# Two groups of stores moved from SyncE's DMA queue: contract's to ScalarE's, expand's sum to GpSimd's

## The chip, the cores and the metric

The kernel runs on one core of a Trainium2 chip, and nothing else uses that core. The metric is the time of one execution on the device in microseconds; smaller is better. A core has five engines, each with its own instruction stream: TensorE (PE), VectorE (DVE), ScalarE (ACT), GpSimd (POOL) and SyncE (SP). They meet only through semaphores. Transfers between the memory of the chip (HBM) and the core's on-chip memory are issued by SP, ACT or POOL and carried out by 16 DMA engines.

## The reference

The input `x` is 2 x 96 x 256 x 256 in float32. There are two layers, each with a group normalisation ahead of it and a residual sum behind it:

```python
x = x + L0(gn(x))     # window attention, then a two-layer MLP with a 5x5 depthwise convolution
x = x + L1(gn(x))     # clustering of points around four centres per 32 x 32 block
# inside L0, after attention has been put together again as x2 (batch, pixels, 96):
y   = gelu(layernorm(tok2) @ fc1_w + fc1_b)               # 96 -> 192 channels
dw  = gelu(depthwise_5x5(y) + dw_b)
tok2 = (y + dw) @ fc2_w + fc2_b + tok2                    # 192 -> 96 channels
```

## The kernel before

The kernel is one program of stages, each a block of its own, with a barrier between one and the next: stats (group statistics of `x`), norm1, attend (the window attention), expand, conv, contract, affine (statistics for the second layer) and cluster. What one stage leaves for the next goes through HBM tensors. The change touches expand and contract.

**Expand** takes 64 steps of four image rows, for both batches (2048 pixels of 96 channels a step). It loads `x` into `xin` (L950) and the attention's result into `ain` (L951), 768 KB each. DVE makes `tin`, the normalised `x` plus the attention's result (L1100). GpSimd adds `xin` and `tin` to `ut`, the residual sum that contract will need (L974). PE, ACT and DVE take the layer norm of `tin` and the first matrix product with its GELU, into `hida` and `hidb`. All these tiles have two buffers (U = 2).

SyncE issues every transfer of the stage, in an order written out by hand. In turn t it waits until DVE and GpSimd are done with step t, loads step t+2, waits for GpSimd's sum of step t and stores `ut` to the HBM tensor `summed` (L954), then waits for ACT's last GELU of step t-1 and stores `hida` (L959) and the two halves of `hidb` (L962) to `hidden`. In 8 of the 64 steps the rows belong to two strips of the convolution, and those stores are issued twice. GpSimd's own stream has only its addition; ahead of it, it waits for `tin`, and for the store of step t-2 to have landed, since that frees the buffer of `ut`.

**Contract** takes 64 steps too. Each loads 2 x 768 KB of the hidden sum into `zin` (L1304) and 768 KB of `summed` into `uin` (L1307), with four buffers each (U = 4). ACT adds a bias to `uin` in place, in two instructions (L1338). PE multiplies `zin` with the second weight matrix in eight matrix products into four PSUM banks (L1326). DVE adds PSUM and `uin` to `out` in four instructions (L1355) and takes statistics of `out` in four more (L1361). `out` is stored to the HBM tensor `x1` (L1313; the trace shows that tensor as `x`), 768 KB a step.

Here too SyncE issues all transfers. In turn t it waits until DVE is done with step t, issues the three loads of step t+4 into the freed buffers, and then the store of step t-1, whose wait is for DVE's step t-1. DVE may write step t only when ACT has shifted `uin` of step t, PE has its product, and the store of step t-4 has landed.

ACT's stream in contract is a loop of shifts that waits for nothing but the loads; its `pipeline` helper runs most of it as a hardware loop. The helper `after(engine, semaphore, per, t, k)` is a wait until a semaphore has counted t x per + k. `pieces(t)` lists a step's row ranges: one for all steps but the last, which has two.

Of the kernel before, what the change touches and what calls it, by code (L numbers as in the profile page):

```python
# [21 lines left out]
ACT = mybir.ActivationFunctionType  # L22
AX = mybir.AxisListType

B, C, H, W = 2, 96, 256, 256
# [59 lines left out]
def stack_count(t, m, unroll):  # L85

    return (t - m + unroll) // unroll


def after(eng, s, per, t, k=0):  # L90

    v = t * per + k
    if not isinstance(v, int) or v > 0:
        eng.wait_ge(s, v)


def pipeline(eng, n, unroll, ahead, behind, step, peel=1, tail=0):

    first, start = -ahead, max(behind, peel)
    loops = (n - max(ahead, tail) - start) // unroll

    def some(t):
        step(t, t % unroll, lambda k: 0 <= k < n)

    for t in range(first, start):
        some(t)
    if loops:
        with eng.Fori(0, loops) as i:  # L110
            for k in range(unroll):
                step(i * unroll + (start + k), (start + k) % unroll, lambda p: True)
    for t in range(start + loops * unroll, n + behind):
        some(t)


def column(ap):

    return ap.rearrange("(c o) -> c o", o=1)
# [758 lines left out]
def stage_expand(nc, e):  # L878


    U = 2
    NT = 4
    RW = 4
    HB = RW * W
    N = B * HB
    CH = H // RW
# [5 lines left out]
    with ExitStack() as ctx:  # L892
        def sb(name, shape, dt=F32):
            return ctx.enter_context(nc.sbuf_tensor(f"ex_{name}", shape, dt))

        def sem(name):
            return ctx.enter_context(nc.semaphore(f"ex_{name}"))

        xin, ain, tin, ut = (sb(n, [C, U, N]) for n in ("xin", "ain", "tin", "ut"))
# [9 lines left out]
        bias = sb("bias", [P, 2])  # L909
# [6 lines left out]
        loaded = [sem(f"loaded{m}") for m in range(U)]  # L916
        stored = [sem(f"stored{m}") for m in range(U)]
        u_out = [sem(f"u_out{m}") for m in range(U)]
        summed, joined, centred, squared, varied, logged, inverted, spread, normed, h_mm, h_act = (
            sem(n) for n in ("summed", "joined", "centred", "squared", "varied", "logged", "inverted", "spread", "normed", "h_mm", "h_act"))  # L920
        a = e.aps
        x4, a4, u4 = (v.rearrange("b c n -> c b n") for v in (e.x, e.attn, e.u))
# [4 lines left out]
        def places(t):  # L927

            k, r = divmod(RW * t, SR)
            return [(k, r)] * (k < NS) + [(k - 1, r + SR)] * (r + SR < RS and k > 0)  # L930

        def issued(m, t):

            return 16 * sum(3 * len(places(q)) for q in range(m, t, U))

        @block.sync
        def _(sp):
            for d, s in ((w1[:], a["L0_conv_fc1_w"]), (vecs[:, 0:1], column(a["L0_conv_norm2_w"])),
                         (vecs[:, 1:2], column(a["L0_conv_norm2_b"])), (fb[:, 0:1], column(a["L0_conv_fc1_b"][0:MA])),
                         (fb[0:MB, 1:2], column(a["L0_conv_fc1_b"][MA:MLP])), (fb[MB:P, 1:2], column(a["L0_conv_fc1_b"][MA:MLP])),  # L940
                         (sel[:], a["c_sel"])):
                sp.dma_start(d, s).then_inc(w_in, 16)

            for t in range(-U, CH + 1):
                m = t % U
                if 0 <= t + U < CH:
                    after(sp, summed, NT, t + 1)
                    after(sp, joined, 1, t + 1)
                    cols = slice((t + U) * HB, (t + U + 1) * HB)
                    sp.dma_start(xin[:, m, :].rearrange("c (b n) -> c b n", b=B), x4[:, :, cols]).then_inc(loaded[m], 16)  # L950
                    sp.dma_start(ain[:, m, :].rearrange("c (b n) -> c b n", b=B), a4[:, :, cols]).then_inc(loaded[m], 16)  # L951
                if 0 <= t < CH:
                    after(sp, joined, 1, t, 1)
                    sp.dma_start(u4[:, :, t * HB:(t + 1) * HB], ut[:, m, :].rearrange("c (b n) -> c b n", b=B)).then_inc(u_out[m], 16)  # L954
                if 0 <= t - 1:
                    o = (m - 1) % U
                    after(sp, h_act, NH, t)
                    for k, r in places(t - 1):
                        sp.dma_start(hidden[0:MA, k, :, r * RUN:(r + RW) * RUN],  # L959
                                     hida[:, o].rearrange("c s r b w -> c s (r b w)")).then_inc(stored[o], 16)  # L960
                        for h in range(2):
                            sp.dma_start(hidden[MA:MLP, k, :, (r + RT * h) * RUN:(r + RT * h + RT) * RUN],  # L962
                                         hidb[h * MB:(h + 1) * MB, o].rearrange("c s r b w -> c s (r b w)")).then_inc(stored[o], 16)
            for m in range(U):
                sp.wait_ge(stored[m], issued(m, CH))
                sp.wait_ge(u_out[m], 16 * (CH // U))

        @block.gpsimd
        def _(pool):
            def step(t, m, has):  # L970
                after(pool, summed, NT, t, NT)
                if has(t - U):
                    pool.wait_ge(u_out[m], 16 * stack_count(t - U, m, U))
                nc.gpsimd.tensor_tensor(ut[:, m], xin[:, m], tin[:, m], ALU.add).then_inc(joined, 1)  # L974
            for t in range(CH):
                step(t, t % U, lambda p: 0 <= p < CH)

# [269 lines left out]
def stage_contract(nc, e):  # L1247

    U = 4
    NT = 4  # L1250
    RW = 4
    HB = RW * W
    N = B * HB
    CH = H // RW
    G = MLP // C
    RUN = B * WB
    with ExitStack() as ctx:
# [7 lines left out]
        uin, out = (sb(n, [C, U, B, HB]) for n in ("uin", "out"))  # L1265
        w2 = sb("w2", [C, G, C])
        b2 = sb("b2", [C, 1])
        shift = sb("shift", [C, B])
        ps = ctx.enter_context(nc.psum_tensor("ct_ps", [C, NT, T], F32))
        w_in, prep = sem("w_in"), sem("prep")  # L1270
        loaded = [sem(f"loaded{m}") for m in range(U)]
        stored = [sem(f"stored{m}") for m in range(U)]
        shifted, f_mm, done, counted = (sem(n) for n in ("shifted", "f_mm", "done", "counted"))
        u4, o4 = (v.rearrange("b c n -> c b n") for v in (e.u, e.x1))
# [3 lines left out]
        def pieces(t):  # L1278

            if t == CH - 1:  # L1280
                return [(0, 2, 0, 0), (2, 2, H - 2, NS - 1)]
            return [(0, RW, PAD + RW * t, RW * t // SR)]
# [3 lines left out]
        def arrived(t, m, per):  # L1286

            if isinstance(t, int):
                return 16 * per * sum(PARTS[q] for q in range(m, t + 1, U))
            return 16 * per * stack_count(t, m, U)  # L1290

        @block.sync
        def _(sp):
            sp.dma_start(w2[:], e.aps["L0_conv_fc2_w"].rearrange("(g c) n -> c g n", g=G)).then_inc(w_in, 16)
            sp.dma_start(b2[:], column(e.aps["L0_conv_fc2_b"])).then_inc(w_in, 16)

            for t in range(-U, CH + 1):
                m = t % U
                if 0 <= t + U < CH:
                    after(sp, done, NT, t + 1)  # L1300
                    for r0, rows, row, k in pieces(t + U):
                        r = row - SR * k
                        for g in range(G):
                            sp.dma_start(zin[:, m, g, :, r0:r0 + rows, :].rearrange("c s r n -> c s (r n)"),  # L1304
                                         z6[g, :, k, :, r * RUN:(r + rows) * RUN]).then_inc(loaded[m], 16)
                        here, there = slice(r0 * W, (r0 + rows) * W), slice(row * W, (row + rows) * W)
                        sp.dma_start(uin[:, m, :, here], u4[:, :, there]).then_inc(loaded[m], 16)  # L1307
                if 0 <= t - 1:
                    o = (m - 1) % U
                    after(sp, done, NT, t)  # L1310
                    for r0, rows, row, k in pieces(t - 1):
                        here, there = slice(r0 * W, (r0 + rows) * W), slice(row * W, (row + rows) * W)
                        sp.dma_start(o4[:, :, there], out[:, o, :, here]).then_inc(stored[o], 16)  # L1313
            for m in range(U):
                sp.wait_ge(stored[m], arrived(CH - 1, m, 1))

# [14 lines left out]
        @block.scalar  # L1331
        def _(act):
            act.wait_ge(prep, 1)

            def step(t, m, has):
                act.wait_ge(loaded[m], arrived(t, m, G + 1))
                for b in range(B):
                    nc.scalar.activation(uin[:, m, b], uin[:, m, b], ACT.Identity, bias=shift[:, b:b + 1]).then_inc(shifted, 1)  # L1338
            pipeline(act, CH, U, 0, 0, step, tail=U)

        @block.vector
        def _(dve):
# [558 lines left out]
```

## Time and profile before

| what | us |
|---|---|
| median of 3 runs | 8724.83 |
| lowest and highest run | 8693.64, 8725.95 |
| the profiled execution | 8712.84 |
| its span, from the first to the last instruction | 8711.1 |
| expand, in that span | 4126 to 5120 |
| conv | 5120 to 5970 |
| contract and affine | 5970 to 6710 |
| cluster | 6710 to 8711 |

The profile is of one execution. Start times are in us from the start of the span. PE is TensorE's matrix products, PEld its weight loads, and SPq, ACTq and POOLq are the streams of the engines that issue transfers. A row of an operation gives its line, the engine, the tile written and the tiles read, with the HBM tensor's name where there is one. "DMA share" is the mean busy share of the 16 DMA engines; the times of packets that overlap on one engine are added, so it can exceed 1.

### The profile page before, as it was taken

Reading aid. Unit: us, or ns where it says so; the run is one execution under the profiler, and the core shown is the slowest. Engines: PE = TensorE matmul, PEld = TensorE weight load, DVE = VectorE, ACT = ScalarE, POOL = GpSimd, SP = SyncE. Lnnn points to the kernel's source line nnn. Section 1 sums busy time; section 2 is a strip of 40 time slices with the busy share of each in tenths; the row PEclk is TensorE's granted clock in tenths of the full one; section 3 lists DMA queues with packets and bytes.
Section 4 is the critical chain, followed back from the end, with each engine's and each line's share of the span. In section 5 each row is a group of like instructions: output and inputs, shape, how many; then the busy total and the mean of one; then the engine's idle time right before and its main releaser. Section 6 shows DMA issues by size and latency. Waiting matters only on the chain. (4 is left out here: it accounts for less than half of the span.)

```text
span 8711.1 us, 169365 instructions
## 1 busy us (share of the span) xinstructions
PE 7805.5 (90%) x49333; PEld 3831.7 (44%) x49333; DVE 6081.5 (70%) x12076; ACT 4993.1 (57%) x7652; POOL 1996.1 (23%) x2821
## 2 busy tenths in 40 slices
PE   2997999999999999996999889997776999979998
PEld 0333555555555555553222235553222444434444
DVE  6336888888888888885444446664444888868887
ACT  1995777777777777775676742222111444434443
POOL 0002444444444444443332222220000000000000
PEclk9998999999999999998899999998887999989999
DMA  7673334433443344332899999999999122112220
GB/s 272 202 213 99 113 115 130 122 114 114 128 125 113 114 127 127 114 113 76 252 284 277 279 264 309 311 309 275 286 266 246 29 58 58 43 44 58 58 58 29
DMA packets 1122688, 1376.94 MB, mean 158 GB/s; under 512 B 122498, under 2 KB 930626, under 8 KB 1103810
## 3 DMA queue, kind: packets, MB, share of 16 engines
q1 hardware_dynamic: 855424, 1149.91, 45.4%
q0 software_dynamic: 30672, 110.12, 5.0%
q10 hardware_dynamic: 236530, 116.22, 4.5%
q8 instruction: 22, 0.36, 0.0%
q14 instruction: 40, 0.33, 0.0%
HBM read 605.70 MB, written 483.26 MB: 125 GB/s over the span
## 5 line engine op out<-in xcount | busy, mean ns | idle before, releaser
L661 DVE TENSOR_REDUCE at_mx<-at_psS 128x2 f32<-128x512 f32 x2888 | 1920.5, 685 | 474.9 <-PE at_psS L484 443.2
L583 ACT ACTIVATE at_pr<-at_psT 128x1024 f32<-128x1024 f32 x1444 | 1441.7, 1027 | 88.7 <-PE at_psT L494 88.2
L484 PE MATMUL at_psS<-at_ks,at_qs 96*128 96x256 bf16 x5776 | 1120.0, 275 | 21.3 <-DVE at_mx L661 7.5
L494 PE MATMUL at_psT<-at_qs,at_ks 98*128 98x256 bf16 x5776 | 872.1, 273 | 16.4 <-ACT at_pr L583 1.4
L1203 PE MATMUL cv_ps<-cv_hin,cv_band 128*128 128x390 f32 x2304 | 774.5, 495 | 79.2 <-POOL cv_band L1191 73.0
L484 PEld LDWEIGHTS at_psS<-at_ks,at_qs 96*128 96x128 bf16 x5776 | 478.0, 98 | 823.8 <-DVE at_mx L661 393.2
L506 PE MATMUL at_psO<-at_pr,at_vs 128*32 128x256 f32 x11552 | 773.0, 385 | 0.1
L1241 DVE TENSOR_TENSOR cv_z<-cv_d,cv_hin 64x1152 f32<-64x1152 f32 x384 | 549.1, 1430 | 294.7 <-ACT cv_d L1220 288.7
L1326 PE MATMUL ct_ps<-ct_zin,ct_w 96*96 96x512 f32 x1024 | 566.5, 717 | 169.4 <-DVE ct_out L1355 143.0
L1631 ACT ACTIVATE cl_fsq<-cl_ps_p 128x512 f32<-128x512 f32 x512 | 303.6, 593 | 693.0 <-PE cl_ps_p L1504 692.9
L744 POOL CAST at_parts<-at_rest 128x512 f32 (+1 forms) x361 | 220.9, 612 | 1746.8 <-DVE at_rest L682 1729.4
L1203 PEld LDWEIGHTS cv_ps<-cv_hin,cv_band 128*128 128x128 f32 x2304 | 430.7, 190 | 423.2 <-issue 60.0
L1504 PE MATMUL cl_ps_p<-cl_g,cl_wft 97*128 97x512 f32 x1024 | 566.3, 636 | 47.4 <-ACT cl_g L1625 45.9
L494 PEld LDWEIGHTS at_psT<-at_qs,at_ks 98*128 98x128 bf16 x5776 | 528.6, 97 | 137.4 <-ACT at_pr L583 62.3
L1220 ACT ACTIVATE cv_d<-cv_ps,cv_bias 128x1170 f32<-128x1170 f32 x192 | 237.5, 1237 | 594.8 <-PE cv_ps L1203 588.4
L1504 PE MATMUL cl_ps_p<-cl_g,cl_wvt 97*128 97x512 f32 x1024 | 573.7, 644 | 0.3
L1108 DVE SCALAR_TENSOR_TENSOR ex_yt<-ex_tin,shift,ex_pr 96x512 f32<-96x512 f32 x256 | 264.1, 1109 | 433.2 <-PE ex_pr L1015 433.2
L1338 ACT ACTIVATE ct_uin<-ct_uin,ct_shift 96x1024 f32<-96x1024 f32 x128 | 139.9, 1140 | 586.8 <-DMA ct_uin<-summed 586.8
L974 POOL TENSOR_TENSOR ex_ut<-ex_xin,ex_tin 96x2048 f32<-96x2048 f32 x64 | 289.4, 4522 | 689.9 <-DVE ex_tin L1100 689.9
L1355 DVE TENSOR_TENSOR ct_out<-ct_ps,ct_uin 96x512 f32<-96x512 f32 x256 | 159.8, 680 | 401.8 <-DMA x<-ct_out 357.6
L746 POOL TENSOR_TENSOR at_parts<-at_rest,at_parts 128x512 f32 (+1 forms) x361 | 418.4, 1159 | 66.6 <-POOL at_parts L744 63.7
L1326 PEld LDWEIGHTS ct_ps<-ct_zin,ct_w 96*96 96x96 f32 x1024 | 195.6, 197 | 540.0 <-issue 356.8
(216 smaller groups left out, 13834.9 us busy)
## 6 DMA issues: line engine op xcount, KB each, us to landing
at_qs<-at_parts SPq DMA_DIRECT2D x2166, 64.0 KB, 2.5
at_ks<-at_parts SPq DMA_DIRECT2D x2166, 64.0 KB, 2.5
cv_hin<-hidden SPq DMA_DIRECT2D x192, 594.0 KB, 5.4
hidden_sum<-cv_z ACTq DMA_DIRECT2D x192, 576.0 KB, 6.9
ct_zin<-hidden_sum SPq DMA_DIRECT2D x126, 768.0 KB, 14.7
hidden<-ex_hida SPq DMA_DIRECT2D x72, 1056.0 KB, 5.8
at_ys<-y_normed POOLq DMA_DIRECT2D x152, 384.0 KB, 6.6
stats_xin<-x SPq DMA_DIRECT2D x24, 2048.0 KB, 7.2
```

The costliest lines, as they stand in the source:

```text
L484: mm = nc.tensor.matmul(psS[:, u % 2, (h % 2) * TOK:(h % 2 + 1) * TOK], qs[0:KQ, m, h, b * TOK + nt * P:b * TOK + nt * P + P], ks[0:KQ, m, ...
L494: mm = nc.tensor.matmul(psT[:, u % 2, h % 2, kt * TOK:(kt + 1) * TOK], ks[0:KM, m, h, b * TOK + kt * P:b * TOK + kt * P + P], qs[0:KM, m, ...
L506: mm = nc.tensor.matmul(psO[h * VW:(h + 1) * VW, b * TOK:(b + 1) * TOK], vs[:, m, b * 2 + kt, h * VW:(h + 1) * VW], pr[:, 2 * b + h // 2, ...
L583: nc.scalar.activation(pr[:, u].rearrange("p h k n -> p h (k n)"), psT[:, u % 2, :, :], ACT.Exp).then_inc(t_exp, 1)
L661: nc.vector.tensor_reduce(mx[:, 2 * hp:2 * hp + 2, b * 2 + nt], psS[:, u % 2, :].rearrange("p (h k) -> p h k", h=2), AX.X, ALU.max).then_i ...
L746: nc.gpsimd.tensor_tensor(part[:, 2, :], rest[:], part[:, 1, :], ALU.subtract).then_inc(qk_lo, 1)
L974: nc.gpsimd.tensor_tensor(ut[:, m], xin[:, m], tin[:, m], ALU.add).then_inc(joined, 1)
L1203: mm = nc.tensor.matmul(ps[:, m % 2, j, 0:JN * NO].rearrange("p (k b o) -> p (k b) o", k=JN, b=B), band[:, m, sh].rearrange("p s r -> p (s ...
L1241: nc.vector.tensor_tensor(z[rows, m].rearrange("p k b w -> p (k b) w"), d[rows, m % 2].rearrange("p j (q o) -> p (j q) o", o=WB + 1)[:, :, ...
L1326: mm = nc.tensor.matmul(ps[:, s, :], w2[:, k, :], zin[:, m, k, :, s, :], start=(k == 0), stop=(k == G - 1))
L1504: nc.tensor.matmul(ps_p[:, u % 2, :], w[:, f * P:(f + 1) * P], g[:, m, h * T:(h + 1) * T], start=True, stop=True).then_inc(S["p_mm"], 1)
L1631: nc.scalar.activation(fsq[:, m, f, h * T:(h + 1) * T], ps_p[:, u % 2, :], ACT.Square).then_inc(S["f_sq"], 1)
```

## The change

In expand, the store of `ut` leaves SyncE's stream. GpSimd issues it itself, right behind its addition, after a wait for that addition to be complete. In contract, the store of `out` leaves SyncE's stream. ACT issues it: in turn t ACT waits for the loads of step t, shifts `uin` of step t, waits until DVE is done with step t-1, and stores that step's `out`. ACT's stream is now written out for all 65 turns instead of running as a loop. Sizes, buffers, arithmetic and the other stages stay as they are.

```diff
@@ stage_expand, sync
-                if 0 <= t < CH:
-                    after(sp, joined, 1, t, 1)
-                    sp.dma_start(u4[:, :, t * HB:(t + 1) * HB], ut[:, m, :].rearrange("c (b n) -> c b n", b=B)).then_inc(u_out[m], 16)
@@ stage_expand, gpsimd
                 nc.gpsimd.tensor_tensor(ut[:, m], xin[:, m], tin[:, m], ALU.add).then_inc(joined, 1)
+                after(pool, joined, 1, t, 1)
+                pool.dma_start(u4[:, :, t * HB:(t + 1) * HB], ut[:, m, :].rearrange("c (b n) -> c b n", b=B)).then_inc(u_out[m], 16)
@@ stage_contract, sync
-                if 0 <= t - 1:
-                    o = (m - 1) % U
-                    after(sp, done, NT, t)
-                    for r0, rows, row, k in pieces(t - 1):
-                        here, there = slice(r0 * W, (r0 + rows) * W), slice(row * W, (row + rows) * W)
-                        sp.dma_start(o4[:, :, there], out[:, o, :, here]).then_inc(stored[o], 16)
@@ stage_contract, scalar
-            def step(t, m, has):
-                act.wait_ge(loaded[m], arrived(t, m, G + 1))
-                for b in range(B):
-                    nc.scalar.activation(uin[:, m, b], uin[:, m, b], ACT.Identity, bias=shift[:, b:b + 1]).then_inc(shifted, 1)
-            pipeline(act, CH, U, 0, 0, step, tail=U)
+            for t in range(CH + 1):
+                m, o = t % U, (t - 1) % U
+                if t < CH:
+                    act.wait_ge(loaded[m], arrived(t, m, G + 1))
+                    for b in range(B):
+                        nc.scalar.activation(uin[:, m, b], uin[:, m, b], ACT.Identity, bias=shift[:, b:b + 1]).then_inc(shifted, 1)
+                if t > 0:
+                    after(act, done, NT, t)
+                    for r0, rows, row, k in pieces(t - 1):
+                        here, there = slice(r0 * W, (r0 + rows) * W), slice(row * W, (row + rows) * W)
+                        nc.scalar.dma_start(o4[:, :, there], out[:, o, :, here]).then_inc(stored[o], 16)
```

## Rows read from the trace of the kernel before

**Rows 1.** The page: span, and its DMA share in 40 equal slices (tenths).

```profile
span 8711.1 us, 169365 instructions
...
DMA  7673334433443344332899999999999122112220
```

**Rows 2.** Busy time by stretch: expand, conv, contract with affine.

```profile
core 0: us, PE busy (x) PEld busy (x) DVE busy (x) ACT busy (x) POOL busy (x), PEclk, DMA share, GB/s
4126.00:5120.00 994.00, 882.29 (x2572) 252.97 (x2572) 450.00 (x520) 676.27 (x898) 289.40 (x64) 0.91 0.90 270
5120.00:5970.00 850.00, 774.46 (x2304) 430.65 (x2304) 550.70 (x404) 238.74 (x193) 187.23 (x192) 0.99 1.07 302
5970.00:6710.00 740.00, 566.58 (x1025) 195.73 (x1025) 324.87 (x515) 141.22 (x129) 0.00 (x0) 0.81 1.02 272
```

**Rows 3.** Waits, 6000 to 6650 (contract): us in total, times, longest us.

```profile
ACT ct_uin L1338 <- DMA ct_uin<-summed: 524.4, 58, 11.0
DVE ct_out L1355 <- DMA x<-ct_out: 335.7, 53, 9.4
```

**Rows 4.** SP's own waits, 6000 to 6650, all of them.

```profile
SPq L1313 <- DVE ct_out L1355: 5.3, 12, 1.1
SPq L1304 <- DVE ct_out L1355: 2.9, 1, 2.9
```

**Rows 5.** Timeline of SP in contract: start us, us, the instruction.

```profile
6298.31 6.17 SPq L1307 DMA_DIRECT2D ct_uin<-summed  x1
6304.52 1.86 SPq L1313 DMA_DIRECT2D x<-ct_out  x1
6306.43 4.65 SPq L1304 DMA_DIRECT2D ct_zin<-hidden_sum  x2
6311.12 3.34 SPq L1307 DMA_DIRECT2D ct_uin<-summed  x1
```

**Rows 6.** DMA issues: times, KB each, median us from issue to landing.

```profile
ct_uin<-summed SPq DMA_DIRECT2D x63, 768.0 KB, 22.6
x<-ct_out SPq DMA_DIRECT2D x63, 768.0 KB, 19.5
```

**Rows 7.** Instructions on tile `ct_uin`: ns min/median/max, first and last start us.

```profile
L1338 ACT ACTIVATE ct_uin<-ct_uin,ct_shift x128: 1131/1140/1149, 5982.7 to 6688.3; 96x1024 f32<-96x1024 f32 x128
```

**Rows 8.** DMA view of 6290 to 6330 (contract): GB/s in slots of 1 us.

```profile
GB/s 297 277 240 256 246 274 262 332 348 320 254 297 283 242 238 246 272 250 324 330 354 277 289 272 250 199 262 231 256 324 293 381 293 266 295 234 219 233 229 256
```

**Rows 9.** DMA view of 4580 to 4620 (expand): GB/s in slots of 1 us.

```profile
GB/s 380 378 222 248 237 229 233 172 246 201 238 328 400 409 398 375 355 352 389 379 345 302 335 327 184 213 254 238 270 396 393 401 381 357 365 363 269 184 254 217
```

**Rows 10.** Timeline of SP in expand, 4570 to 4650, in parts.

```profile
4580.85 1.79 SPq L950 DMA_DIRECT2D ex_xin<-x  x1
4582.69 1.32 SPq L951 DMA_DIRECT2D ex_ain<-attended  x1
4584.05 0.45 SPq L954 DMA_DIRECT2D summed<-ex_ut  x1
...
4625.98 0.40 SPq L959 DMA_DIRECT2D hidden<-ex_hida  x1
...
4638.52 0.40 SPq L959 DMA_DIRECT2D hidden<-ex_hida  x1
```

**Rows 11.** Instructions on tile `ex_ut`: ns min/median/max, first and last start us.

```profile
L974 POOL TENSOR_TENSOR ex_ut<-ex_xin,ex_tin x64: 4496/4527/4540, 4140.4 to 5081.6; 96x2048 f32<-96x2048 f32 x64
L954 SPq DMA_DIRECT2D summed<-ex_ut x64: 311/451/2073, 4145.8 to 5093.5; - x64
```

**Rows 12.** SP's own waits, 4200 to 5050, and the count of one issue.

```profile
SPq L959 <- ACT ex_hidb L1050: 453.5, 55, 19.6
...
hidden<-ex_hida SPq DMA_DIRECT2D x72, 1056.0 KB, 5.8
```

**Rows 13.** Stores issued by GpSimd and by ACT in other stages: ns min/median/max.

```profile
L724 POOL DMA_DIRECT2D attended<-at_av x120: 653/656/679, 956.5 to 3926.4; - x120
...
L1224 ACTq DMA_DIRECT2D hidden_sum<-cv_z x192: 378/448/476, 5146.1 to 5965.5; - x192
```

**Rows 14.** Tile `ex_tin`: idle time before its instructions, us and times, by releaser.

```profile
  DMA ex_ain<-attended: 92.5, 41
```

## The prediction

> **What bounds the kernel now.** The page comes first [rows 1]: the DMA digit is 9 in nearly every slice from the 20th to the 31st, and both edits fall there. The busy table by stage says more [rows 2]. Expand holds 994 us of the span, conv 850, contract 740. Cluster and everything before expand aren't touched. In contract the DMA engines are busy at a share of 1.02, while PE is busy 567 of 740 us, DVE 325 and ACT 141; in expand the share is 0.90, with PE busy 882 of 994 us. The reader should see that contract has one full resource, the transfers, and expand two that are nearly full.
>
> Next, who waits in contract. DVE's `ct_out` waits 335.7 us for its own earlier stores, ACT's `ct_uin` 524.4 us for loads [rows 3]. It's tempting to take the 335.7 us as what the move is worth. The SP queue says otherwise: in 650 us it waits for DVE 5.3 and 2.9 us in all [rows 4]. It is always issuing, and each issue takes long: 6.17, 1.86, 4.65 for two and 3.34 us [rows 5]. So the queue is full, and a store's 19.5 us to landing, like a load's 22.6 us [rows 6], is time in line. Whoever waits, waits for the transfers' rate. A step takes (6688.3 - 1.1 - 5982.7) / 63 = 11.2 us [rows 7] (1.1 us being the last step's first activation) and moves 4 x 768 KB = 3.15 MB, which is 281 GB/s.
>
> That rate has two levels. In the strip of 1 us slots [rows 8] the slots lie near 260 GB/s, except two to four at 320 to 354 every 11 us or so. Stores are the fast part. Expand's strip shows it without mixture [rows 9]: loads of `x` and `attended` are issued from 4580.85 and the store of `ut` at 4584.05 [rows 10], behind each other in one queue. The strip then has nine slots from 172 to 248 (mean 225) for the loads' 1.57 MB, three of 398 to 409 for the 0.79 MB store, and 345 to 389 for the stores of `hidden`. So loads run at about 225 GB/s and stores at about 400.
>
> Last, expand's order. A step is (5081.6 - 4140.4) / 63 = 14.9 us [rows 11]. SP waits 453.5 us of 850 for ACT before the store of `hida` may go [rows 12], and the loads of the next step stand behind that wait. Its transfers, by the rates above, take 7.0 us for loads (1.57 / 0.225), 2.0 for the sum, and 4.4 for `hidden` (1056 KB and twice 264 KB, 1.62 MB, at about 366): 13.4 us. In 8 of 64 steps `hidden` is stored twice (72 issues of `hida` for 64 steps [rows 12]), 17.8 us, so 13.95 on average. Where the transfers let it, a step takes 4638.52 - 4625.98 = 12.5 us [rows 10]; that is compute's own length.
>
> **The change part by part.**
>
> *What issue costs.* On SP the `ut` store's issue takes 0.45 us (median) [rows 11] and stands behind the loads and before SP's long wait, so taking it off SP gives nothing. On GpSimd the nearest row is a 384 KB store, 0.656 us [rows 13]; `ut` takes 4.5 of 14.9 us [rows 11], so 64 x 0.66 = 42 us lie in GpSimd's idle time. It waits there only for its own addition, which it has just finished, and behind it is the next addition, some 10 us away. If that cover were gone, the 42 us would stand in full. On ACT a store of 576 KB took 0.448 us [rows 13]; 65 of them, 29 us, lie beside 141 us of busy time in 740. If the full SP queue also held ACT back, the row would be SP's own 2 to 6 us [rows 5]; with 2.2 us of shifting that is under 9 us of an 11.2 us step, so still hidden.
>
> *The new waits.* In contract ACT now shifts step t, waits for DVE's step t-1, and issues its store. Queued behind this is the shift of step t+1, for which DVE waits one step later; DVE is busy 325 / 64 = 5.1 us a step, so there is room. The store is no longer behind the three loads of a later step, and DVE's wait for it should go nearly whole. What is late next is `ct_uin`'s load: the time of line moves from the stores to the loads, and the 335.7 us turn up there, but for what the rate gains.
>
> *The rate, contract.* The trace of before shows no stage with these loads on one queue and stores on another, so I bound it. At one end the engines take the same time for each packet whatever the queue: 0. At the other the store's 2.0 us hide wholly behind loads that wait for memory: 2.0 x 64 = 128 us, which leaves 9.2 us a step against PE's 567 / 64 = 8.9, so PE doesn't yet stop it. Below nothing is possible too: the slots where both kinds are in the air could be slower than either alone, but none of the fast slots shows it. The slots of contract with stores (332, 348, 320 at 6297 to 6300) move 1.0 MB in 3 us; 0.79 MB at 400 and 0.21 at 260 one after the other would take 2.8. So the mixture that drifts about now gains nothing, and I stay near the lower end: 0.4 us a step, 25 us. Conv, which has its loads on SP and stores on ACT, moves 302 GB/s at a share of 1.07 [rows 2]; that keeps me off zero.
>
> *The rate, expand.* Today the `ut` store follows the loads; it will start as its addition ends, while the loads of a later step are under way. Say it shares with as many bytes of loads: 0.79 MB each now takes 2.0 + 3.5 = 5.5 us. The slots in which stores of `hidden` give way to loads read 302 to 335 [rows 9]; at 335 the 1.57 MB take 4.7, so 0.8 us are saved per step, 51 us in all. Not all counts: a step can't go under 12.5 us, and the loads themselves land later by part of the store's time. I take 30 us. The bounds: up to 120 us, if 2.0 us vanish from 56 ordinary steps and 8 double ones down to compute's floor; down to a loss of 82 us, worked out below.
>
> Sum: 25 + 30 = 55 us, against the profiled execution's 8712.8 us: 8658. The median of the three runs is 12 us above that execution, which would give 8670; I name 8665.
>
> **The rivals.**
>
> *The queue doesn't matter.* Both stages move the same bytes through the same 16 engines, contract at a share above 1. If a packet costs the same wherever it was issued, contract stays at 11.2 us and expand's line of transfers at 13.95: 8713 to 8725. For it: the mixed slots of contract above. Against it: conv's 302 GB/s. This is a rule of the Trainium skill as well (DMA: Bandwidth & Descriptors, section Issuing engines are not separate DMA queues): transfers from different issuers run on the same engines and interleave, so spreading them saves issue time alone. By that rule the sum would be zero, as issue time is hidden in both stages.
>
> *Stores hide wholly behind loads.* 128 us in contract and some 100 in expand: about 8490. For it: loads at 225 and stores at 400 GB/s are held by different things. Against it: the drift's mixture shows no gain, and expand has 12.5 us of compute underneath.
>
> *The sum's store gets in the way of the loads (slower).* DVE's `ex_tin` already waits for `ex_ain`, 41 times in the stage, 92.5 us in all [rows 14]. Today that load goes ahead of the store in one line. On its own queue the store takes its 2.0 us out of the middle of the load; 41 x 2.0 = 82 us, and with nothing gained in contract 8795. It decides where the load ends the step's wait, thus in the steps at 12.5 us; in the others the line of transfers is as long as before and nothing is lost.
>
> **How the numbers follow.** The forecast has 0.50, with its own range 8610 to 8700; the first rival 0.28, the second 0.10, the slower one 0.12. About half a per cent, 44 us, is what a measurement can tell from no change here, thus below 8681 is faster. Of the forecast's 0.50 some 0.42 lie below 8681 and 0.08 within; with the rivals that gives faster 0.52, same 0.36, slower 0.12. The range leaves out most of the second rival and half of the slower one: 8560 to 8770.
>
> **What would show it right or wrong.** Contract: DVE's wait for `ct_out` nearly gone, `ct_uin`'s or PE's wait for loads longer, steps of 10.8 us, a rate near 290 GB/s. At 11.2 us the first rival holds. Expand: the `ut` store issued within 1 us of the addition's end, steps near 14.5 us, `ex_ain` landing a little later. If `ex_tin`'s wait for it grows to 150 us or so, the slower rival has come. The forecast falls if ACT's store issues take over 5 us each and the shifts come late, or if the rate moves by more than a tenth in either direction.

## The result and the profile after

| | median, us | lowest to highest | runs |
|---|---|---|---|
| before | 8711.62 | 8681.65 to 8737.84 | 18 |
| after | 8676.81 | 8654.24 to 8703.61 | 18 |

The ratio is 0.9959, with a 95% interval of 0.9946 to 0.9973: 35 us less, within the half per cent that the prediction called no change, but clear of zero. The profiled execution of after (span 8652.7 us) is at the fast end of its runs, so its 58 us against the span of before overstate the gain.

Where the 58 us went can be read by stage. First and last starts of the same instructions, kernel after:

```profile
L971 POOL TENSOR_TENSOR ex_ut<-ex_xin,ex_tin x64: 4491/4521/4533, 4143.8 to 5071.3; 96x2048 f32<-96x2048 f32 x64
L973 POOL DMA_DIRECT2D summed<-ex_ut x64: 651/658/671, 4148.6 to 5076.1; - x64
...
L1333 ACT ACTIVATE ct_uin<-ct_uin,ct_shift x128: 1132/1142/1150, 5977.9 to 6634.2; 96x1024 f32<-96x1024 f32 x128
...
L1338 ACTq DMA_DIRECT2D x<-ct_out x65: 323/324/473, 5987.9 to 6641.4; - x65
```

Contract's first-to-last falls from 705.6 us [rows 7] to 656.3, by 49 us; a step takes (656.3 - 1.1) / 63 = 10.4 us instead of 11.2. Expand's falls from 941.2 us [rows 11] to 927.5, by 14. The issues cost what the rows of before said: 0.658 us on GpSimd, 0.324 us on ACT.

Waits in contract, kernel after, 6000 to 6600 (us in total, times, longest):

```profile
ACT ct_uin L1333 <- DMA ct_uin<-summed: 469.2, 57, 9.0
...
DVE ct_out L1354 <- PE ct_ps L1319: 291.9, 203, 4.4
PE ct_ps L1319 <- DMA ct_uin<-summed: 107.3, 52, 3.9
```

The same waits in the kernel before, 6000 to 6650:

```profile
PE ct_ps L1326 <- DVE ct_out L1355: 135.3, 54, 5.9
DVE ct_out L1355 <- PE ct_ps L1326: 22.6, 9, 6.2
PE ct_ps L1326 <- DMA ct_uin<-summed: 4.3, 2, 2.5
```

DVE's 335.7 us of waiting for its own stores [rows 3] are gone entirely. PE now waits for `uin`'s load (107.3 us, where it was 4.3), and DVE for PE (291.9, where it was 22.6). Less waiting for one thing has mostly become waiting for another, as the prediction said it would. What did change is the rate: 302 GB/s in the window 6000 to 6600, where the kernel before has 279. DMA view of contract, kernel after, 6000 to 6600, and then the strip of 1 us slots from 6290 to 6330:

```profile
DMA packets 69944, 181.11 MB, mean 302 GB/s; under 512 B 3670, under 2 KB 3670, under 8 KB 69941
## 3 DMA queue, kind: packets, MB, share of 16 engines
q1 hardware_dynamic: 57980, 135.82, 85.2%
q10 hardware_dynamic: 11961, 45.26, 19.5%
```

```profile
GB/s 408 315 250 213 234 252 221 242 264 422 422 399 295 240 221 236 264 215 244 340 432 403 401 254 217 236 250 244 229 256 418 422 399 326 250 223 236 258 211 258
```

Set this strip beside that of before [rows 8]. There the slots wander between 199 and 381. Here they have two clean levels: some 3.5 slots near 410 every 10.5 us, then loads alone near 240. ScalarE's queue (q10) carries 0.79 MB a step, but the fast slots move more: while a store runs, nearly as many bytes of loads go beside it. From 6299 to 6302 it is 0.57 MB of loads beside 0.68 MB of the store, 414 GB/s in all. The single packets show it too. Between 6050 and 6590 a 4 KB packet of a load takes 273 ns (median) in the slots without a store and 159 ns in the slots that a store fills.

Expand, waits and SP's own waits of after, 4200 to 5050:

```profile
DVE ex_tin L1099 <- DMA ex_ain<-attended: 97.5, 42, 8.2
```

```profile
SPq L956 <- ACT ex_hidb L1049: 483.8, 56, 22.8
SPq L950 <- DVE ex_tin L1099: 47.4, 42, 2.0
```

SP waits for ACT as it did [rows 12], and the loads of the next step still stand behind that wait.

### The profile page after: what moved, and what is told of

Read it like the earlier page. It is cut to its first block and busy times, and to the rows that moved or that the text cites. A ratio compares the mean times of both kernels' runs of the same rounds, so it can differ in the third digit from the quotient of the medians.

```text
span 8652.7 us, 169308 instructions
## 1 busy us (share of the span) xinstructions
PE 7759.4 (90%) x49333; PEld 3819.5 (44%) x49333; DVE 6095.5 (70%) x12076; ACT 4991.5 (58%) x7652; POOL 2037.2 (24%) x2885
## 5 line engine op out<-in xcount | busy, mean ns | idle before, releaser
L1319 PE MATMUL ct_ps<-ct_zin,ct_w 96*96 96x512 f32 x1024 | 540.0, 688 | 143.3 <-DMA ct_uin<-summed 141.6
L541 PE MATMUL at_psM<-at_xw,at_wqk 97*128 97x512 f32 x722 | 391.9, 625 | 38.1 <-POOL at_xw L734 37.3
L506 PEld LDWEIGHTS at_psO<-at_pr,at_vs 128*32 128x32 f32 x11552 | 301.5, 109 | 278.6 <-issue 134.7
```

The source lines that it names most:

```text
L506: mm = nc.tensor.matmul(psO[h * VW:(h + 1) * VW, b * TOK:(b + 1) * TOK], vs[:, m, b * 2 + kt, h * VW:(h + 1) * VW], pr[:, 2 * b + h // 2, ...
L541: nc.tensor.matmul(psM[:], wqk[:], xw[:, n % 2, :], start=True, stop=True).then_inc(qk_mm, 1)
L1319: mm = nc.tensor.matmul(ps[:, s, :], w2[:, k, :], zin[:, m, k, :, s, :], start=(k == 0), stop=(k == G - 1))
```

## The experiments

### Each half alone

Contract alone puts expand's store back on SyncE (the first hunk of the diff undone); expand alone leaves contract as it was.

> Only contract's stores are moved to ScalarE's queue; expand stays as before. Theory A (stores on a queue of their own alternate with loads that wait for memory, so they cost no time): contract's step 10.4 us instead of 11.2, the time 40 to 50 us under before. If expand's half carries the gain that was timed (35 us in the median): within 15 us of before.

> Only expand's store of the sum is moved to GpSimd's queue; contract stays as before. Theory A for this stage: the stage is held less by the DMA queue than by SyncE's order, so 0 to 15 us under before. Rival (the store takes time out of the loads' way): up to 20 us over before, with contract's half gaining that much more.

Contract alone: 8646.63 us against 8693.06, ratio 0.9947 (0.9929 to 0.9965), 46 us less; its step is 10.4 us. Expand alone: 8700.17 against 8693.06, ratio 1.0014 (1.0000 to 1.0028): no gain, if anything 12 us more, which is the side that the rival expected. The whole gain is contract's. Expand's 14 us in the trace above lie within the scatter of single executions: with the store on SyncE, first-to-last of `ut` is 941.2 us before, 956.4 here, and 933.5 and 929.1 in the next two kernels; with the store on GpSimd it is 927.5 after and 938.8 here.

In expand alone `ex_tin` waits 112.6 us, 47 times, for its load (92.5 and 41 before [rows 14]):

```profile
  DMA ex_ain<-attended: 112.6, 47
```

Single executions scatter here as well. Over the whole stage this wait is 92.5, 99.4, 97.2 and 96.3 us in the four kernels that issue the store from SyncE behind the loads (before, contract alone, and the next two), and 107.5, 112.6, 99.6 and 116.9 us in the four that issue it from GpSimd with expand otherwise unchanged (after, expand alone, and two further below). So the store does seem to get into the loads' way, by some 13 us on average, a sixth of what the slower rival charged.

### Is it the wait or the queue?

```diff
+                if 0 <= t < CH:
+                    after(sp, done, NT, t + 1)
+                    for r0, rows, row, k in pieces(t):
+                        here, there = slice(r0 * W, (r0 + rows) * W), slice(row * W, (row + rows) * W)
+                        sp.dma_start(o4[:, :, there], out[:, m, :, here]).then_inc(stored[m], 16)
                 if 0 <= t + U < CH:
                     after(sp, done, NT, t + 1)
...
-                if 0 <= t - 1:
-                    o = (m - 1) % U
-                    after(sp, done, NT, t)
-                    for r0, rows, row, k in pieces(t - 1):
...
-                        sp.dma_start(o4[:, :, there], out[:, o, :, here]).then_inc(stored[o], 16)
```

> Contract's stores stay on SyncE's queue, but SyncE issues the store of step t as soon as DVE is done with it, ahead of the loads of step t+4, one turn earlier than before. Theory A (what counts is that loads and stores alternate packet by packet): one queue, no alternation, step 11.2 us, within 10 us of before. Rival B (what counts is DVE's wait for its own store, 335 us in the trace of before): the wait falls to nearly nothing and the step goes to 10.4 us as with ScalarE, 40 to 50 us under before.

8689.28 us against 8693.06, ratio 1.0001 (0.9987 to 1.0016). What ended DVE's idle time before `ct_out` in this kernel:

```profile
  PE ct_ps L1325: 360.7, 231
  DVE ct_out L1355: 2.2, 14
  ACT ct_uin L1337: 1.6, 6
```

No wait for a store is left, and the time hasn't moved. Rival B falls: 335 us in the table of waits were worth 11 us at most by the interval, as the transfers behind them were the bound. Its profiled step is 10.8 us, so the order may gain a little that the timed runs don't show.

The same stores, issued by GpSimd:

```diff
+        @block.gpsimd
+        def _(pool):
+            for t in range(1, CH + 1):
+                o = (t - 1) % U
+                after(pool, done, NT, t)
+                for r0, rows, row, k in pieces(t - 1):
...
+                    pool.dma_start(o4[:, :, there], out[:, o, :, here]).then_inc(stored[o], 16)
```

This is a new stream in contract; ACT's loop stays as before.

> Contract's stores are issued by GpSimd, which has nothing else to do there; ACT's stream and expand stay as before. Theory A: any second queue does, step 10.4 us or a little less, 40 to 50 us under before; and if the 6 us from ACT's issue to the first packet come from sharing descriptor generation with SyncE, the store starts within 2 us of its issue here. Rival C (ScalarE's queue in particular, or the loop of ACT written out, makes the gain): within 10 us of before.

8651.79 us against 8693.06, ratio 0.9959 (0.9938 to 0.9979), with first-to-last of `ct_uin` at 648 us. Either second queue does, and ACT's loop is as before here; rival C falls. The expected explanation of the late start, that ScalarE shares the generation of descriptors with SyncE, falls as well, since a store from GpSimd was to start within 2 us: its stores too take 10.3 us to landing and start some 6 us after their issue. GpSimd, 6298 to 6322, and the strip 6290 to 6330:

```profile
6298.26 0.63 POOL L1342 DMA_DIRECT2D x<-ct_out  x1 [9.65 <-DVE ct_out L1358]
6308.60 0.63 POOL L1342 DMA_DIRECT2D x<-ct_out  x1 [9.71 <-DVE ct_out L1358]
```

```profile
GB/s 246 252 240 252 369 416 420 399 244 233 250 256 244 258 307 424 422 393 303 248 254 246 254 242 299 399 432 401 330 244 254 262 256 373 422 420 344 254 256 244
```

The issue at 6298.26 is followed by fast slots from 6304 on. Where these 6 us are spent stays open.

### What holds expand?

The changed kernel, with the loads of expand issued by GpSimd right behind its addition, so that they no longer follow SP's wait for ACT (`load` issues the two transfers taken from SyncE).

```diff
 @block.sync
-                if 0 <= t + U < CH:
-                    after(sp, summed, NT, t + 1)
-                    after(sp, joined, 1, t + 1)
-                    cols = slice((t + U) * HB, (t + U + 1) * HB)
-                    sp.dma_start(xin[:, m, :].rearrange("c (b n) -> c b n", b=B), x4[:, :, cols]).then_inc(loaded[m], 16)
-                    sp.dma_start(ain[:, m, :].rearrange("c (b n) -> c b n", b=B), a4[:, :, cols]).then_inc(loaded[m], 16)
 @block.gpsimd
                 after(pool, joined, 1, t, 1)
+                if t + U < CH:
+                    load(t + U, m)
                 pool.dma_start(u4[:, :, t * HB:(t + 1) * HB], ut[:, m, :].rearrange("c (b n) -> c b n", b=B)).then_inc(u_out[m], 16)
```

> The changed kernel, and in expand GpSimd also issues the loads of step t+2, right behind its addition of step t; SyncE keeps only the stores of the hidden tensor. Theory D (expand is held by SyncE's order: the loads of the next step stand behind its wait for ACT, 484 us in the trace of the changed kernel, so moving the sum's store could gain nothing): the loads start some 10 us earlier, ex_tin's wait for them goes from 107 us to under 30, steps fall from 14.7 us to between 12.6 and 13.5, and the time is 75 to 130 us under the changed kernel's, thus 110 to 165 under before. Rival E (the transfers' rate holds expand): steps stay within 0.3 us of 14.7 and the time within 20 us of the changed kernel's. Rival F (compute alone holds it): the same.

8590.23 us against 8701.66, ratio 0.9871 (0.9849 to 0.9893), 111 us under before. No row of `ex_tin` waiting for a load is left. The additions:

```profile
L973 POOL TENSOR_TENSOR ex_ut<-ex_xin,ex_tin x64: 4497/4524/4940, 4150.2 to 5005.8; 96x2048 f32<-96x2048 f32 x64
```

A step takes 855.6 / 63 = 13.6 us, most of them 12.5; theory D had expected 12.6 to 13.5. This kernel moves the loads ahead and also gives them another queue than the stores of `hidden`. For their wait it is the time of issue that counts:

```profile
4573.24 4.50 POOL L973 TENSOR_TENSOR ex_ut<-ex_xin,ex_tin 96x2048 f32<-96x2048 f32 x1 [5.80 <-DVE ex_tin L1103]
4578.69 0.65 POOL L964 DMA_DIRECT2D ex_ain<-attended  x1
```

The issue of `ain`'s load is over 1.6 us after the addition's end (median; 10.6 in the changed kernel) and 16.2 us before DVE starts on that step's `tin` (9.4). Its median from issue to landing is 8.4 us, in the changed kernel 10.2 and in the next kernel, where `ex_tin` waits 5.2 us in all, 9.9. So a load that was no faster would be in time. SyncE's order held the loads, not the queue that the sum's store stood in, and that is why moving it gained nothing. How much of the shorter step comes on top from the second queue stays open. Then the sum's store went back to SyncE, ahead of its wait for ACT:

> As the kernel in which GpSimd issues expand's loads, but the store of the sum goes back to SyncE, ahead of its wait for ACT, as it was before the change. Theory D (the order of the loads is what held expand; the sum's store may be on either queue): steps within 0.3 us of 13.6, the time within 20 us of that kernel's (1.3% under before). Rival: once the order is loosened the transfers' rate counts, and a sum's store in line with hidden's on SyncE's queue costs up to 0.8 us a step, 50 us.

8560.91 us against 8702.08, ratio 0.9825 (0.9801 to 0.9848). That is 29 us under the kernel with the store on GpSimd; theory D had allowed 20 either way and the rival expected a loss, so neither gave this. The two kernels were timed on different chips, each against its own runs of before, and their intervals just miss each other; their profiled spans are 21 us apart. This version is the fastest measured here: contract's stores on ScalarE, expand's loads on GpSimd, and the sum's store left where it was. In the loosened order the change's second half costs time, some 20 to 40 us by these numbers. The rows show one place for part of it, ACT waiting for `hidden`'s stores to land before it may write `hida` again, 25.0 us here and 48.0 with the store on GpSimd:

```profile
  DMA hidden<-ex_hidb: 25.0, 7
```

```profile
  DMA hidden<-ex_hidb: 48.0, 8
```

### Why do stores fit beside loads?

The prediction said that loads wait for memory. If rows that start 256 KB apart were slow, longer rows should help contract:

```diff
-    e.u = dram("summed", (B, C, HW))
+    e.u = dram("summed", (B, C, HW + 1024))[:, :, 0:HW]
```

(and 4 KB more in each channel of `hidden_sum`, likewise)

> The changed kernel, with each channel's row of the two HBM tensors that contract loads (summed and hidden_sum) 4 KB longer, so that rows no longer start at multiples of 256 KB and 576 KB. Nothing else changes. Theory G (loads alone run at 235 GB/s because memory is slow for rows that lie so; the stores alternate into that slack): contract's loads alone go to 300 GB/s or more, the step from 10.4 us to between 8.5 and 9.5, 55 to 120 us under the changed kernel's time. Rival H (the loads are slow for another reason, such as their number of packets): step 10.4 us, within 15 us of the changed kernel.

8671.92 us against 8701.66, ratio 0.9965 (0.9951 to 0.9979), as the changed kernel. Its strip, 6290 to 6330, still has loads alone near 240 GB/s, so theory G falls:

```profile
GB/s 223 242 242 231 303 416 410 416 291 231 229 231 240 236 238 365 408 428 397 223 240 225 244 236 242 250 406 432 397 346 217 242 233 233 240 250 236 358 422 414
```

Then the price by itself: a stage ahead of the kernel that only moves packets of 4 KB, in groups of eight transfers.

> The changed kernel with a small stage ahead of it, which only measures: six groups of eight transfers from SyncE, each group alone, all in packets of 4 KB: loads into 96 partitions from rows 256 KB apart, loads into 96 partitions from one contiguous stretch, the same two into 128 partitions, then stores from 96 and from 128 partitions to rows 256 KB apart. Theory L (the number of partitions decides): both loads into 96 near 235 GB/s, both into 128 near 400. Theory M (the place in memory decides): loads from rows 256 KB apart near 235 for 96 and 128 alike, contiguous ones near 400. Theory N (any loads in packets of 4 KB): all four near 235. Stores near 400 in all.

Windows inside the six groups, in the order of the text above (the last column is GB/s):

```profile
8.00:30.00 22.00, 0.00 (x0) 0.00 (x0) 0.00 (x0) 0.00 (x0) 0.00 (x0) 1.00 1.04 246
36.00:56.00 20.00, 0.00 (x0) 0.00 (x0) 0.00 (x0) 0.00 (x0) 0.00 (x0) 1.00 1.04 274
61.00:79.00 18.00, 0.00 (x0) 0.00 (x0) 0.00 (x0) 0.00 (x0) 0.00 (x0) 1.00 1.03 413
84.00:101.00 17.00, 0.00 (x0) 0.00 (x0) 0.00 (x0) 0.00 (x0) 0.00 (x0) 1.00 1.03 413
110.00:120.00 10.00, 0.00 (x0) 0.00 (x0) 0.00 (x0) 0.00 (x0) 0.00 (x0) 1.00 1.01 334
131.00:148.00 17.00, 0.00 (x0) 0.00 (x0) 0.00 (x0) 0.00 (x0) 0.00 (x0) 1.00 1.02 405
```

Into 96 partitions 246 and 274, into 128 partitions 413 both times, from the same rows 256 KB apart and from a contiguous stretch. It's the destination that decides, as theory L has it; the place in memory makes 11% for 96 partitions and nothing for 128. The stores from 96 partitions missed the expected 400: 334 in this window, and less behind it, so that their whole group takes 22.1 us from first to last packet, 285 GB/s. From 128 it is 405. Mark the share as well: it is 1.04 at 246 and 1.03 at 413, so a full share doesn't mean that the engines are moving all they can.

> The changed kernel with another measuring stage ahead of it, packets of 4 KB throughout: groups of eight loads into partitions 0 to 95, 32 to 127, 0 to 63, and 32 to 95; then eight loads into partitions 0 to 95 and eight stores from as many, issued in turn on SyncE's queue; then the same sixteen with the loads on SyncE's queue and the stores on ScalarE's. Theory L2 (loads wait for the on-chip memory's write ports, of which partitions 0 to 63 reach half, and which 0 to 95 load unevenly; stores don't, and on a queue of their own alternate with loads): 246 GB/s for 0 to 95 and 32 to 127, about 200 for 0 to 63, over 300 for 32 to 95 though it has as many partitions; one queue 270 to 300 GB/s over the sixteen, 44 us; two queues 380 to 410, 32 us. Theory L1 (the number of partitions alone decides, wherever they are): 0 to 63 and 32 to 95 alike, under 246. Theory K (an engine's time per packet is the same wherever it was issued): both mixed groups alike, near 44 us.

Again in the order of the text: four groups of loads, loads and stores in turn on one queue, loads on SyncE's with stores on ScalarE's:

```profile
25.00:47.00 22.00, 0.00 (x0) 0.00 (x0) 0.00 (x0) 0.00 (x0) 0.00 (x0) 1.00 1.04 253
53.00:75.00 22.00, 0.00 (x0) 0.00 (x0) 0.00 (x0) 0.00 (x0) 0.00 (x0) 1.00 1.03 258
81.00:97.00 16.00, 0.00 (x0) 0.00 (x0) 0.00 (x0) 0.00 (x0) 0.00 (x0) 1.00 1.04 205
102.00:110.00 8.00, 0.00 (x0) 0.00 (x0) 0.00 (x0) 0.00 (x0) 0.00 (x0) 1.00 1.02 372
118.00:150.00 32.00, 0.00 (x0) 0.00 (x0) 0.00 (x0) 0.00 (x0) 0.00 (x0) 1.00 1.03 338
160.00:188.00 28.00, 0.00 (x0) 0.00 (x0) 0.00 (x0) 0.00 (x0) 0.00 (x0) 1.00 1.02 403
```

Partitions 0 to 63 take 205 GB/s and 32 to 95 take 372, with as many partitions each: L1 falls, and L2 stands for the loads. Its clause that stores don't wait for the ports isn't shown, as stores from 96 partitions were slower than from 128. And the change itself, without the kernel around it: the same sixteen transfers run at 338 GB/s on one queue and 403 on two. From first to last packet they take 39.8 and 34.4 us, where theory L2 had 44 and 32. One queue did better than the 270 to 300 that theory L2 gave it; its slots of up to 422 GB/s suggest that neighbouring transfers overlap by themselves. Theory K falls. Whether loads alone, spread over two queues, would run faster as well, no run here shows.

The Trainium skill (SBUF — State Buffer, section Door 1: The DMA port swizzle (why `[64,N]` ≈ `[32,N]`)) says that a transfer's rate depends on how many of 16 ports its partitions reach, that 0 to 63 reach only 8, and that 32 further on is the same port. The trace agrees: 205 GB/s for 0 to 63, 372 for 32 to 95. By its table 0 to 95 reach all 16 ports, with twice as many partitions on eight of them. By the number of ports alone they would do as well as 0 to 127, and there the measurement differs, 253 against 413; that loads collide there is this document's inference from 253 GB/s, and no run here shows the ports one by one.

Last, how much of a store is free. Every store of contract was issued twice, the second to a scratch tensor:

> The changed kernel, with every store of contract issued twice from ScalarE's queue, the second time to a scratch tensor of the same layout: 50 MB more to move. Theory A (the loads hold contract at some 235 GB/s whether or not stores run beside them; stores alternate into the slack): contract's step stays between 10.4 and 10.9 us and the rate in the stage rises to 365 GB/s or more; the time 0 to 30 us over the changed kernel's. Rival K (every packet takes its time of an engine, so stores cost their own 2.0 us): the step goes to 12.4 us, the time 125 us over the changed kernel's.

8748.19 us against 8702.08, ratio 1.0056 (1.0034 to 1.0077), where the changed kernel has 0.9959: about 1%, 84 us more. First-to-last of `ct_uin` is 722.2 us, 66 more than in the changed kernel, a step of 11.4, so the second store costs 1.0 us and not 2.0, and not nothing either. Both expectations missed. The slots of the changed kernel show where the 1.0 us comes from. Between 6050 and 6590 the 287 slots without a store move 243 GB/s of loads. The 145 slots that a store fills (over 180 GB/s of it) move 227 GB/s of the store and 178 of loads. So a store of 0.79 MB runs for 3.5 us, and in that time the loads fall behind by 65 GB/s, 0.23 MB, which takes them 0.9 us to make up. From this an estimate: a step's loads alone take 2.36 / 0.243 = 9.7 us, with one store 10.6 (measured 10.4), with two 11.6 (11.4). Before, all stand in one line: 0.79 / 0.41 + 2.36 / 0.24 = 11.8 (measured 11.2). That neighbours on one queue overlap a little there too would explain the difference, as 338 GB/s above do against 288 for 253 and 334 strictly in turn. The strip of the kernel with stores twice shows the longer fast stretch:

```profile
GB/s 403 418 414 412 397 266 233 242 250 340 416 426 410 410 420 404 264 236 229 262 227 244 393 414 410 420 428 397 330 236 258 418 424 420 414 420 414 334 215 254
```

## Why the prediction was right, and where not

The time lies in the range and on the forecast side, 35 us where 55 were forecast; at 0.41% it falls among the changes under half a per cent, which were given 0.36. The sum was near by two errors that partly cancel, contract's 21 us too small and expand's 30 us too large; that is luck.

**What bounds contract.** Right: the transfers, and not DVE's wait for its stores, which would "turn up" at the loads. The wait is gone, and PE waits for `uin` and DVE for PE; ACT's own wait for that load did not grow (488.0 us before and 469.2 after, from 6000 to 6600). With the wait gone but one queue, nothing is gained.

**The rate in contract, 25 us.** Mis-sized: 46 us measured with this half alone. The step that failed is "so the mixture that drifts about now gains nothing, and I stay near the lower end". It judged two queues by what one queue's drift does: there 0.21 MB of loads went beside a store, at 333 GB/s in all; on two queues it is 0.6 MB, at 405. Conv's 302 GB/s, which stood against it, was the better witness. The same step in expand put the mixture at 335 GB/s.

**The rate in expand, 30 us.** Failed: nothing, or a loss of up to 24 us. The step was "0.8 us are saved per step", which priced the line of transfers. The prediction had the real bound in its own words, "the loads of the next step stand behind that wait", and then didn't ask what the move does for it. It does nothing: the loads wait for SP as before. Moving the loads themselves took the ratio from 0.9959 to 0.9871, some 77 us more. Two of its workings here don't come out either. From its own 13.4 us down to the floor of 12.5 in 56 steps, and 2.0 us in 8, is 66 us and not up to 120. And of the nine slots read as loads, those up to 4584.5 still carry `hidden`'s last packets, of 1056 bytes; the loads run from there to 4591.3, again 7 us.

**The slower rival.** Its mechanism seems to exist (on average 96 us of waiting with the store on SyncE, 109 with it on GpSimd), at a sixth of the price.

**The queue doesn't matter.** Wrong for contract. The rule of the Trainium skill (DMA: Bandwidth & Descriptors, section Issuing engines are not separate DMA queues), that issuing from several engines saves issue time alone, differs from the measurement: the same transfers ran at 338 GB/s from one issuer and 403 from two. That they interleave on the same engines is just what shows in the difference: a packet of a load takes 273 ns without a store beside it and 159 with one, so it does not cost the same wherever its neighbours come from. For expand the rival's outcome came, for another reason.

**Why loads are slow.** The prediction's "loads that wait for memory" is wrong as far as it means HBM: other row distances changed nothing in contract and 11% at most in the measuring stage, and other destination partitions took loads from 205 to 413 GB/s.

**The issue costs and ACT's new order** were right: hidden, and DVE waited for a shift only 4.2 us in 600.

## What to carry to other kernels

A large wait in the table is worth only what the thing behind it lets go: ask whether the queue that serves it is ever idle. Where loads can't use the engines' full rate, put stores on another queue so that the two alternate, and measure loads alone, not in a mixture, before pricing that. Before moving a transfer to another issuer, look for the wait that stands ahead of the transfer that is late; that is the one to move.

## What wasn't expected of the hardware

Loads into partitions 0 to 95 ran at 246 to 274 GB/s, into 0 to 127 at 413, into 0 to 63 at 205 and into 32 to 95 at 372, all at a DMA share of 1.02 to 1.04. Stores from 96 partitions ran at 334 in a steady window, 285 over their whole group, and from 128 at 405 in the measuring stage. A load beside a store on another queue lost only 65 of 243 GB/s, so a store of 0.79 MB cost 0.9 us by the estimate above. And a store issued on an idle queue started some 6 us late beside a full one, from ScalarE and from GpSimd alike.
